# A two-layer attention and mixture-of-experts kernel: a short first phase for two batches, the rest of the setup as small items in the dense attention's opening, and the sparse layer's weights turned during the first routing

**Profiler page.** The page is one execution under the profiler, slowest core; times in us unless marked ns, Lnnn a source line. Parts: engine busy times, 40 slices in busy tenths (PEclk is TensorE's granted clock), DMA queues, the critical chain, the costliest instruction groups (busy, mean ns, idle before and its releaser), DMA issues. The chain is left out here.

```text
span 1035.7 us, 19914 instructions
## 1 busy us (share of the span) xinstructions
PE 836.8 (81%) x6405; PEld 630.4 (61%) x6407; DVE 649.6 (63%) x1344; ACT 449.9 (43%) x741; POOL 425.4 (41%) x411
## 2 busy tenths in 40 slices
PE   1578899999985679999844889999885739999954
PEld 1445565666543679999731556666543729999941
DVE  4466688777734622222147689999986666666647
ACT  4333344444342244444230666666562215555522
POOL 2004666666884022222140245555454015555522
PEclk9788899999998579999975899999997559999987
DMA  6044364354411211111073455554410302222234
GB/s 192 23 133 119 88 144 124 113 116 119 119 57 40 83 36 32 41 33 34 21 160 101 125 135 138 134 132 129 133 45 27 107 22 65 69 71 71 72 121 154
DMA packets 127903, 95.23 MB, mean 92 GB/s; under 512 B 16056, under 2 KB 120795, under 8 KB 127708
## 3 DMA queue, kind: packets, MB, share of 16 engines
q1 hardware_dynamic: 103932, 57.57, 21.8%
q10 hardware_dynamic: 18336, 21.56, 6.4%
q0 software_dynamic: 5568, 15.25, 5.0%
HBM read 67.01 MB, written 26.50 MB: 90 GB/s over the span
## 5 line engine op out<-in xcount | busy, mean ns | idle before, releaser
L711 ACT ACTIVATE a_pt<-ps 128x512 f32<-128x512 f32 x256 | 144.9, 598 | 176.4 <-PE ps L1023 159.2
L519 POOL TENSOR_TENSOR a_pt<-a_pt,a_counts 128x512 int32<-128x512 int32 x128 | 164.0, 1306 | 113.1 <-ACT a_pt L711 112.5
L789 DVE TENSOR_REDUCE a_m<-ps 128x2 f32<-128x512 f32 (+1 forms) x256 | 164.8, 681 | 54.0 <-PE ps L1003 26.7
L1689 PE MATMUL ps<-f_xsT,f_w 128*128 128x128 f32 x1232 | 150.6, 279 | 0.0
L1689 PEld LDWEIGHTS ps<-f_xsT,f_w 128*128 128x128 f32 x1232 | 146.1, 196 | 0.1
L1000 PE MATMUL ps<-a_ks,a_qs 96*128 96x256 bf16 x512 | 113.4, 292 | 39.0 <-DVE a_m L789 24.7
L1719 PE MATMUL ps<-w,f_hT 128*128 x616 | 142.8, 380 | 2.1 <-DVE f_y L1550 1.3
L1719 PEld LDWEIGHTS ps<-w,f_hT 128*128 128x128 f32 x616 | 112.6, 190 | 15.8 <-issue 2.9
L1523 DVE TENSOR_TENSOR f_hT<-ps,f_b 128x512 f32<-128x512 f32 (+1 forms) x58 | 50.2, 866 | 110.8 <-PE ps L1689 108.9
L818 DVE RECIPROCAL a_sums<-a_sums 128x128 f32<-128x128 f32 x128 | 112.8, 918 | 4.7 <-ACT a_out L641 4.7
L1023 PE MATMUL ps<-a_qs,a_ks 99*128 99x256 bf16 (+1 forms) x512 | 95.4, 279 | 19.2 <-ACT a_pt L711 10.9
(11 more groups left out here) (263 smaller groups left out, 1268.9 us busy)
## 6 DMA issues: line engine op xcount, KB each, us to landing
w<-in_L_ffn_W ACTq DMA_DIRECT2D x32, 512.0 KB, 4.1
parts<-a_parts SPq DMA_DIRECT2D x32, 384.0 KB, 3.1
a_qs<-parts SPq DMA_DIRECT2D x192, 64.0 KB, 2.7
a_ks<-parts SPq DMA_DIRECT2D x180, 64.0 KB, 2.6
normed<-f_xn SPq DMA_DIRECT2D x8, 512.0 KB, 3.4
w<-results SPq DMA_DIRECT2D x10, 256.0 KB, 6.7
x<-in_x ACTq DMA_DIRECT2D x1, 2048.0 KB, 17.5
a_ctx<-in_ctx SPq DMA_DIRECT2D x8, 256.0 KB, 3.5
```

Of the source, the lines that this page charges most:

```text
L519: nc.gpsimd.tensor_tensor(bits, bits, counts[p][:, :], ALU.mult).then_inc(s["p"], 1)
L711: nc.scalar.activation(pt[:, n % PB, :], ps_st[:, n % 2, :], ACT.Exp).then_inc(s["p" if sparse else "exp"], 1)
L789: nc.vector.tensor_reduce(dst, src, AX.X, ALU.max).then_inc(s["max"], 1)
L1689: op = nc.tensor.matmul(ps_h[p][:, f * P:(f + 1) * P], w1[p][:, k * F + f * P:k * F + (f + 1) * P], xsT[p][:, k, :], start=k == 0, stop=k ...
```

**Timings so far.**

| | before |
| --- | --- |
| median of 3 runs, us | 1035.38 (1032.77 to 1037.82) |
| profiled execution, us | 1037.42 |
| its span, us | 1035.7 |
| granted TensorE clock, mean | 0.895 |
| PE / PEld busy | 81% / 61% |
| DVE / ACT / POOL busy | 63% / 43% / 41% |

**Task.**

```python
# layer 0: dense attention, mask True means "not seen"; every projection is x @ W.T + b
score = jnp.where(mask, jnp.float32(-1000000000.0), score)      # (8, 16, 256, 256)
attn = jax.nn.softmax(score, axis=-1)
x = jnp.einsum('bhnm,bhmd->bhnd', attn, vh)
return x @ Wo.T + bo
# layer 0: 4 experts, the best one of each token (256 -> 1024 -> 256, gelu)
# layer 1: block-sparse attention without biases or mask (blocks of 64)
# layer 1: 8 experts, the best two of each token (256 -> 512 -> 256, relu), then a norm
x = x + _L0_xattn_ref(_layernorm(x), ctx_1024, ctx_1024, mask, ...)
x = x + _L0_ffn_ref(_layernorm(x), ...)
x = x + _L1_xattn_ref(_layernorm(x), ctx_1024, ctx_1024, ...)
x = x + _L1_ffn_ref(_layernorm(x), ...)
```

**Patch.** The first phase loads and prepares only what batches 0 and 1 need: their rows of x and of the mask, and Wk, Wq and Wv of layer 0. The remaining loads are issued behind these and waited for later. The dense attention's opening goes keys first. The turn of Wo and the mask tables are sixteen items there, numbered 0 to 15, which pass through two banks of PSUM: TensorE fills a bank, ScalarE reads it out, and item n waits for the read-out of item n - 2. Items 4 to 10 stand between the heads of `scores_q` for batch 0. The split of bo moves behind the first maxima. In mixture 0 the four weights of layer 1 are loaded ahead of the gate's bias, and turned after the rank matmul. In the sparse attention the `times` table is made at the start, and the mixture's results come back in four loads, two of which are issued between the stores and stacks of batch 0. The attention loops are the same but for ScalarE's waits ahead of the first expert weights. Cut to its core:

```diff
...
+            load_x(sp, 0, T0, F["x"])
+            load(sp, 1, s["raw"])
+            load_context(sp, 0)
             for dst, name in ((c.bq, "bq"), (c.bk, "bk")):
                 for t in range(KT):
                     sp.dma_start(dst[:, t:t + 1], ins[f"L0_xattn_{name}"][t * P:(t + 1) * P].rearrange("(p o) -> p o", o=1)
-                                 ).then_inc(s["bias"], 16)
-            for dst, name in ((c.bv, "bv"), (c.bo, "bo")):
-                sp.dma_start(dst[:, :], ins[f"L0_xattn_{name}"].partition_broadcast(P)).then_inc(s["bias"], 16)
-            sp.wait_ge(s["bo_step"], 5)
-            sp.dma_start(c.bo3[:, :], bo_part[:, :, :]).then_inc(s["bo_out"], 16)
-            sp.wait_ge(s["unseen"], 1)
-            sp.dma_start(c.unseen_dram.rearrange("(o b) k -> o (b k)", o=1), unseen[:, :]).then_inc(s["unseen_out"], 16)
-            sp.wait_ge(s["unseen_out"], 16)
-            sp.wait_ge(s["bias"], 6 * 16)
-            sp.wait_ge(s["bo_out"], 16)
+                                 ).then_inc(F["bias"], 16)
+            load_context(sp, 1)
+            sp.dma_start(c.bv[:, :], ins["L0_xattn_bv"].partition_broadcast(P)).then_inc(F["bias"], 16)
+            sp.dma_start(c.bo_row, ins["L0_xattn_bo"].partition_broadcast(1)).then_inc(F["bo"], 16)
+            load_x(sp, T0, NT, F["x_rest"])
...
+            load_mask(act, 0, T0, F["mask"])
+            load(act, 0, s["raw"])
+            load(act, 2, s["raw"])
+            load_mask(act, T0, NT, F["mask_rest"])
+            load(act, 3, F["raw_o"])
+            for n in (1, 0):
+                act.wait_ge(s["wt_ps"], 2 - n)
+                nc.scalar.copy(c.wT[0][:, n, :, :], ps_w[:, n, :].rearrange("p (k e) -> p k e", k=KT)).then_inc(s["wt"], 1)
+            act.wait_ge(s["eps"], 1)
+            nc.scalar.activation(c.rstd0[:, 0:T0], c.mv[:, 0:T0, 1], ACT.Sqrt).then_inc(s["root"], 1)
             act.wait_ge(s["kept_ps"], 1)
-            nc.scalar.copy(c.kept[:, :], ps_kept).then_inc(s["kept"], 1)
+            nc.scalar.copy(c.kept[:, 0:T0 * P], ps_kept).then_inc(s["kept"], 1)
+            act.wait_ge(s["wt_ps"], 3)
+            nc.scalar.copy(c.wT[0][:, 2, :, :], ps_w[:, 2, :].rearrange("p (k e) -> p k e", k=KT)).then_inc(s["wt"], 1)
...
+            store_part(0, 1)
+            stack_first(1, slice(0, H), "k_first")
+            if sparse:
+                fetch(2)
+            store_part(0, 0)
+            stack_first(0, slice(0, H // 2), "stack_lo")
+            stack_first(0, slice(H // 2, H), "stack_hi")
+            if sparse:
+                fetch(3)
             else:
-                for b in range(2):
-                    load(b, b)
-            sp.wait_ge(s["mark"], 3 if sparse else 2)
-            for p in range(2):
-                sp.dma_start(ks[p][SROWS:FALL, :, :], marks[SROWS:FALL, :].unsqueeze(1).broadcast_to([MR, H, S])
-                             ).then_inc(s["kmark"], 16)
-                if not sparse:
-                    sp.dma_start(qs[p][FALL:KROWS, :, :], fall.unsqueeze(1).broadcast_to([1, H, S])
-                                 ).then_inc(s["kmark"], 16)
-            if sparse:
-                store_part(0, 1)
-                stack_first(1, slice(0, H), "k_first")
-                store_part(0, 0)
-                stack_first(0, slice(0, H // 2), "stack_lo")
-                stack_first(0, slice(H // 2, H), "stack_hi")
-                sp.wait_ge(s["k_first"], SLOTS * 16)
-            else:
-                store_parts(0)
-                stack(0, 0, 0)
-                stack(0, 0, 1)
+                mark_rows()
+            sp.wait_ge(s["k_first"], SLOTS * 16)
             store_parts(1)
             stack(1, 1, 0)
+            if not sparse:
+                sp.wait_ge(s["item"], 4)
+                sp.dma_start(c.unseen_dram[0:2].rearrange("(o b) k -> o (b k)", o=1), c.unseen[:, 0:2 * S]).then_inc(s["unseen_out"], 16)
             max_rows(0, 0)
+            if not sparse:
+                sp.wait_ge(s["bo_step"], 5)
+                sp.dma_start(c.bo3[:, :], bo_part).then_inc(s["bo_out"], 16)
+                sp.wait_ge(s["item"], 16)
+                sp.dma_start(c.unseen_dram[2:B].rearrange("(o b) k -> o (b k)", o=1), c.unseen[:, 2 * S:]).then_inc(s["unseen_out"], 16)
...
+            def c_first(b):
+                act.wait_ge(s["cT_ps"], b + 1)
+                nc.scalar.copy(cT[b][:, :, :], c.ps[:, 4, :].rearrange("p (k q) -> p k q", k=KT)).then_inc(s["cT"], 1)
+
+            def floor_rows(lo, hi):
+                for t in range(lo, hi):
+                    nc.scalar.activation(c.floor[:, t, :], c.mask8[:, t, :], ACT.Copy, scale=c.depth[:, t:t + 1]).then_inc(s["floor"], 1)
+
+            item_ps = lambda n: c.ps[:, 2 + n % 2, :]
+
+            def woT_in(n):
+                act.wait_ge(s["item_ps"], n + 1)
+                nc.scalar.copy(woT[:, :, :].rearrange("p r e -> p (r e)"), item_ps(n)).then_inc(s["item"], 1)
+
+            def allow(n, b):
+                act.wait_ge(s["item_ps"], n + 1)
+                nc.scalar.activation(c.allowed[:, b, :], item_ps(n), ACT.Identity, bias=c.one[:, 0:1], scale=1 / NEG).then_inc(s["item"], 1)
+
+            def unseen_in(n, g):
+                act.wait_ge(s["item_ps"], n + 1)
+                nc.scalar.activation(c.unseen[:, 2 * g * S:2 * (g + 1) * S], item_ps(n)[0:1, :], ACT.Relu, bias=c.less[0:1, 0:1], scale=-1 / NEG
+                                     ).then_inc(s["item"], 1)
+
+            def kept_in(n, g):
+                act.wait_ge(s["item_ps"], n + 1)
+                nc.scalar.copy(c.kept[:, 2 * g * S:2 * (g + 1) * S], item_ps(n)).then_inc(s["item"], 1)
...
+                c_first(0)
+                x_first(0)
+                floor_rows(0, 2 * QT)
+                k_high(0)
+                middle(0, 1, kf, s["k_rest"], s["k_mid"])
+                high(0, 0, qf, s["qf"], s["q_sent"], s["q_hi"])
+                c_first(1)
+                x_first(1)
+                middle(0, 0, qf, s["q_rest"], s["q_mid"])
+                woT_in(0)
+                allow(1, 0)
+                allow(2, 1)
+                unseen_in(3, 0)
+                high(1, 0, qf, s["qf"], s["q_sent"], s["q_hi"])
+                middle(1, 0, qf, s["q_rest"], s["q_mid"])
+                k_high(1)
+                middle(1, 1, kf, s["k_rest"], s["k_mid"])
+                root(2)
+                count_in(0, 0)
+                act.wait_ge(s["unseen_out"], 16)
                 fall_in(0, 0)
                 fall_in(1, 1)
-                count_in(0, 0)
+                act.wait_ge(s["keep"], 2)
+                for g in range(1, 4):
+                    kept_in(3 + g, g)
+                floor_rows(2 * QT, NT)
+                for b in range(2, B):
+                    allow(5 + b, b)
+                for g in range(1, 4):
+                    unseen_in(12 + g, g)
+                root(3)
...
+                        else:
+                            act.wait_ge(s["unseen_out"], 32)
+                            act.wait_ge(s["bo_out"], 16)
+                            act.wait_ge(s["item"], 16)
                         load_weights(i)
...
+                norm_tokens(0)
+                norm_tokens(1)
+                dve.wait_ge(F["mask_rest"], 16)
+                nc.vector.tensor_reduce(c.every[:, 2 * QT:], c.mask8[:, 2 * QT:, :], AX.X, ALU.min).then_inc(s["every"], 1)
+                dve.wait_ge(s["every"], 1)
+                nc.vector.tensor_scalar(c.keep[:, 2 * QT:], c.every[:, 2 * QT:], -1.0, 1.0, ALU.mult, ALU.add).then_inc(s["keep"], 1)
+                nc.vector.tensor_scalar(c.depth[:, 2 * QT:], c.every[:, 2 * QT:], NEG, -NEG, ALU.mult, ALU.add).then_inc(s["keep"], 1)
+                k_rest(0)
+                dve.wait_ge(F["bias"], 5 * 16)
+                q_out(0)
+                k_low(0)
+                q_rest(0)
+                q_low(0)
+                q_out(1)
                 dve.wait_ge(s["cst"], 2)
-                norm_tokens(0)
-                q_out(0)
-                norm_tokens(1)
-                for b in range(2):
-                    q_rest(b)
-                    k_rest(b)
-                    q_low(b)
-                    k_low(b)
-                    if b == 0:
-                        q_out(1)
+                v_out(0, 0)
+                q_rest(1)
+                q_low(1)
+                k_rest(1)
+                k_low(1)
+                dve.wait_ge(F["x_rest"], 16)
+                take(2)
+                deviations(2)
...
+            def item(n):
+
+                if n >= 2:
+                    pe.wait_ge(s["item"], n - 1)
+                return c.ps[:, 2 + n % 2, :]
+
+            def turn_wo(n):
+                out = item(n)
+                pe.wait_ge(F["raw_o"], 16)
+                for k in range(KT):
+                    for t in range(KT):
+                        col = (k * KT + t) * P
+                        op = nc.tensor.transpose(out[:, col:col + P], c.raw[3][:, t, k * P:(k + 1) * P], c.ident[:, :])
```

(200 more changed lines are left out.)

189 lines of the change are left out of this document (75 added, 114 removed).

**After the run.**

| | before | after |
| --- | --- | --- |
| median, us (4 runs each, side by side) | 1036.6 (1032.77 to 1038.2) | 1023.43 (1022.73 to 1026.5) |
| profiled execution, us | 1037.42 | 1022.73 |
| its span, us | 1035.7 | 1021.0 |
| granted TensorE clock, mean | 0.895 | 0.896 |

What follows compares the result with a forecast made beforehand. The prediction took the kernel, where the change acts, as bound by a chain of dependent steps, not throughput. Its terms, -29.5 + 18.5 + 5 - 3 = -9, gave 1026 us, 8 times in 10 between 1013 and 1037.

Steps and rivals of the forecast that it cites:

- First score 29.5 us earlier: Start through dense attention's opening: shorter first phase and keys-first opening bring first score from 66.5 to near 37 us.
- forecast 14: End of first phase: attention begins near 14 us instead of 40.5, as only 1.4 MB of inputs is awaited.
- about 11 us of loads and 3 of turning and roots: First phase: 1.4 MB of inputs takes about 11 us, turns and roots 3 more.
- shrink from 26 to 23 us: Dense attention's opening, keys first: takes about 23 us instead of 26.
- 18.5 us given back between the first score and the first exponential: Dense attention after first score: unseen-row wait, items and bias DMA delay `scores_k` from about 17.5 to 36 us, costing 18.5.
- 5 us in the routing, for 1 MB of weights queued ahead of the gate's bias: First routing: VectorE's wait for the gate's bias grows by up to 8 us at x's rate; 5 taken.
- The sparse opening wins about 3 us.: Opening of the sparse attention: the change saves about 3 us there.
- The strongest way to slower: Dense opening and first routing: items hold back 30 us and the 1 MB costs its full 8, giving 1041 us.

**Why the prediction was right, and where two of its terms were wrong.**

The forecast was 1026 us, from 1013 to 1037, and faster with a chance of 0.67. The median is 1023.4 us, at a ratio of 0.9893. **The main cause of the measured 11 us is not where the change's bulk lies: it is the sparse attention's opening.** With that opening alone put back, the changed kernel took 1033.1 us instead of 1023.4, a ratio of 0.9984 (0.9967 to 1.0001) to the kernel before; with that opening alone changed, the kernel before took 1026.0 us instead of 1034.9. In that opening the first store of parts no longer queues behind 2 MB of loads, and VectorE takes the first maxima ahead of most of its statistics, with the times table made earlier; point 4 has the shares. Everything else, the short first phase, the items and the moved weights, nets about 2 us.

1. *First score 29.5 us earlier.* It came 24.9 us earlier. The first phase ended at 15.3 us (forecast 14), but not as forecast, with about 11 us of loads and 3 of turning and roots: in the trace of the changed kernel the last load that it needs, Wv, let TensorE start at 9.2 us, and turning, copying and the roots took the other 6.1. (At the rate of x, 2 MB in 17.5 us, 1.4 MB would be 12.3 us and not 11.) The opening behind it did not shrink from 26 to 23 us; it took 26.4. That trace shows the store of batch 0's query parts behind the six loads that stack its keys: issued at 30.2 us, with its own stacking only at 36.6, where the store of the key parts, with nothing of that size ahead of it, needed 2.8 us, from 24.6 to 27.3. No run changed this, so it is read from the trace only.
2. *18.5 us given back between the first score and the first exponential.* Right in mechanism and nearly in size: 19.1 us. The forecast named both waits, ScalarE's for the unseen rows and TensorE's for the bias. With ScalarE's wait moved behind the items, the first exponential came 7.6 us earlier and the kernel took 1015.3 us instead of 1023.4; with the bias split and stored earlier it came 4.5 us earlier and the kernel took 1021.6 us, a difference that shows in the stage and not surely in the total. The two were not tried together, and no run accounts for the remaining 7 us. The forecast put the first `scores_k` at 17.5 us after the first score before and at 36 after; it came at 19.5 and 38.5, so both ends were too early by about the same, and the difference came out. One wait it did not name: the statistics of batches 2 and 3 stand ahead of the first maxima here too, VectorE starts these 3.6 us after the first score (0.65 before), and TensorE stands 2.5 us for them at 46.0 us. No run moved them.
3. *5 us in the routing, for 1 MB of weights queued ahead of the gate's bias.* The right wait, with 3.5 us in size: the gate's bias kept VectorE waiting 4.19 us behind the weights, and 0.65 us when it was put ahead of them, where the stage went back from 42.6 to 39.1 us. The working was not right in kind: it took the whole as time of the transfer, at the rate of x, which had shared the engines with 2 MB of weights and the mask. In the traces 2.0 us of the longer wait are the four issues of about 0.5 us each that stand ahead of the bias on SyncE, and 1.6 us are its landing, 4.2 us instead of 2.6. The Trainium skill, on the page "DMA: Bandwidth & Descriptors", section "Queues, rings and completion order", says that each engine takes descriptors in the order of its ring. By that rule a small load starts behind what its queue was given before it, and the trace agrees for the 1.6 us of landing; the 2.0 us of issue are not of that kind.
4. *"The sparse opening wins about 3 us."* **This step failed.** It rested on no row and named no wait, and the term turned out to be four fifths of the result. It measured 8.9 us in the traces and 9.7 and 8.9 us in the two runs that swapped that opening. Two things add up there. All 2 MB of the mixture's results were loaded ahead of the first store of parts; with the loads alone put there again the kernel took 1027.1 us, 3.65 us more, and its first sparse exponential came 4.4 us later. And VectorE made the statistics of all twelve remaining tiles and the times table ahead of the first maxima, while the first scores stood ready: from the first score to the first maximum it took 6.6 us before and 1.4 us after. Putting that order back as well cost another 6.05 us, some 1.4 of them because the opening so put back is longer than the one before was.

So the total was near partly by luck, because two errors met: the front gained 4.6 us less than forecast and gave back 0.6 more, the routing cost 1.5 less, the sparse opening won 5.9 more. -9 + 4.6 + 0.6 - 1.5 - 5.9 = -11.2, against -11.1 by the ratio. (The two profiled executions differ by 14.7; the other 3.5 lie in the sparse loop and mixture 1, where no effect is shown.)

The strongest way to slower, items that hold back 30 us and a full 8 us in the routing, did not come about.

**What to carry to other kernels.**

An opening is a chain, and 25 us taken from its first link were worth only 5.8 us at the first exponential, since work that moved out of the way, and waits with it, had been put between two links further on: ask of each moved piece which wait of which engine it now stands in front of. In an in-order engine's program, put a wait for a DMA behind all work that does not need its data; that one move was worth 8 us here. Before pricing a change with several parts, open the trace at every part: a small one, an order of VectorE's work and two delayed loads, carried most of the gain.

**What the runs showed of the hardware that was not expected.**

A store of 384 KB took 9.6 us from issue to the work that waited for it with 2 MB of loads issued just ahead on the same queue, and 4.5 us with 0.5 MB ahead. Issuing four loads of 256 KB kept SyncE 2.0 us, which was more of the delay of the small load behind them than their transfers were (1.6 us). And the short first phase drew 260 GB/s at a DMA share of 0.94 over its 15.3 us, against 123 GB/s at 0.44 over the 40.5 us of the first phase before. Its end is not set by that traffic: all loads are issued in the first 7 us, the last that the phase needs was in at 9.2 us, and what still landed until 15.3 us was for later stages.
